# A two-pass graph layer in float32: another order of the opening's queues, and t turned once and copied

### What is the reference?

```python
h = jnp.maximum(_layernorm(x, axis=-1), 0.0)
u = par_u[0] * par_u[1] * (diag_u[:, None] * h[:2048] @ W_u) + h[:2048]
i = par_i[0] * par_i[1] * (diag_i[:, None] * h[2048:] @ W_i) + h[2048:]
e = jnp.concatenate([u, i], axis=0)
h2 = adj @ (adj.T @ e)
out = (h2 - mu) * jax.lax.rsqrt(var + LN_EPS) * ln_gamma + ln_beta + h   # mu, var: of each row of h2
return x + out
```

### What was edited?

Six things are changed together.

- The loads: x's units 3, 4 and 5 are issued on SyncE's queue between the first loads of the panels, the panels' loads come in another order, and `cols` of panel 1 comes after the five loads of panel 2.
- `centred` has four slots in place of two, so a unit's centring waits for the reader of an older unit only at unit 5.
- VectorE, ScalarE and TensorE have the units' work in another order, with steps of two or three units in flight.
- The scaling of `diag_s` is done by GpSimd instead of VectorE.
- TensorE's warm-up is four rounds at the start instead of three there and three after unit 1; the last first products are in the order panel 0 groups 2, 3, 4, then panel 1 groups 2, 3, 4, and `keep_t` of panel 0 is asked for as soon as panel 0 is complete.
- In every panel `t_sum` is 64 x 256 instead of 64 x 512; VectorE turns t into the first 32 partitions only (2 transposes instead of 8), and ScalarE makes the three rotated copies (6 copies, `spread_t`).

```diff
@@ sync
+            load_x(0)
+            sp.dma_start(smalls[:], small).then_inc(s_small, 16)
+            load_natural(0, 0)
+            load_x(3)
+            load_natural(1, 0)
+            load_x(4)
+            load_x(5)
+            for m in (1, 2):
                 for g in range(2):
                     load_natural(g, m)
             for g in range(2):
-                load_cols(g)
+                for m in (3, 4):
+                    load_natural(g, m)
+            load_cols(0)
             for g in range(2, PANELS):
...
                     load_natural(g, m)
+                if g == 2:
+                    load_cols(1)
                 sp.wait_ge(s_loaded_done, g - 1)
                 load_cols(g)
@@ scalar
+            def spread_t(g, a):
+
+                act.wait_ge(s_t_part, g + 1)
+                for q in range(1, QUADRANTS):
+                    part = t[Q * q:Q * (q + 1), a]
+                    nc.scalar.copy(part[:, :, 0:QUADRANTS - q], t[0:Q, a, :, q:QUADRANTS])
+                    last = nc.scalar.copy(part[:, :, QUADRANTS - q:QUADRANTS], t[0:Q, a, :, 0:q])
+                last.then_inc(s_t, 1)
...
             def step(g, a, half):
                 keep_t_high(g, a, firsts(g, GROUPS - 1))
+                spread_t(g, a)
@@ vector
-                low, high = (v.rearrange("p (b j) -> p b j", b=BLOCKS).unsqueeze(2).to_broadcast([D, BLOCKS, 2, P])
-                             for v in (t_acc[0:D, a, 0:WIDE], t_high[:]))
-                nc.vector.tensor_tensor(t_sum[:].rearrange("p b (n j) -> p b n j", n=2), low, high,
-                                        ALU.add).then_inc(s_t_sum, 1)
+                nc.vector.tensor_tensor(t_sum[:], t_acc[0:D, a, 0:WIDE], t_high[:], ALU.add).then_inc(s_t_sum, 1)
                 dve.wait_ge(s_t_sum, g + 1)
                 for d in range(D // Q):
-                    for q in range(QUADRANTS):
-                        last = nc.vector.transpose(t[Q * q:Q * (q + 1), a, :, :, Q * d:Q * (d + 1)],
-                                                   t_sum[Q * d:Q * (d + 1), :, Q * q:Q * q + P].rearrange(
-                                                       "p b (u j) -> p b u j", j=Q))
-                last.then_inc(s_t, 1)
+                    last = nc.vector.transpose(t[0:Q, a, :, :, Q * d:Q * (d + 1)],
+                                               t_sum[Q * d:Q * (d + 1), :].rearrange("p (b u j) -> p b u j", b=BLOCKS,
+                                                                                     j=Q))
+                last.then_inc(s_t_part, 1)
...
+            sum_squares(5)
+            turn_strips(0, 0, 0, 0)
+            deviation(5)
+            embed_part(4)
+            scale_by_diag(5)
+            embed(4)
+            embed_part(5)
+            embed(5)
+            turn_strips(0, 0, 0, 1)
+            keep_t(0, 0)
+            turn_strips(0, 0, 0, 2)
+            turn_strips(0, 0, 0, 3)
             for m in range(TURNED):
                 turn_strips(1, 1, 0, m)
+            keep_t(1, 1)
             middle_steps(dve, step)
@@ tensor
             weights(0)
+            turn_unit(2)
             weights(1)
-            warm(WARM_LATER)
+            weights(2)
             pe.wait_ge(s_e, 1)
             first(0, 0, 0, 0, range(2))
+            turn_unit(3)
             first(1, 1, 0, 0, range(2))
-            turn_unit(2)
+            turn_unit(4)
+            weights(3)
...
+            pe.wait_ge(s_e, 3)
+            first(0, 0, 0, 1)
+            turn_unit(5)
+            first(1, 1, 0, 1)
+            weights(4)
+            weights(5)
+            for m in (2, 3, 4):
                 pe.wait_ge(s_e, m + 2)
                 first(0, 0, 0, m)
-                turn_unit(m + 2)
-                first(1, 1, 0, m, range(2))
-                weights(m + 2)
-                if m == GROUPS - 3:
-                    turn_unit(m + 3)
-                first(1, 1, 0, m, range(2, HALF))
-            weights(LATER - 1)
-            pe.wait_ge(s_e, LATER - 1)
-            first(0, 0, 0, GROUPS - 2)
-            pe.wait_ge(s_e, LATER)
-            first(0, 0, 0, GROUPS - 1)
-            first(1, 1, 0, GROUPS - 2)
-            first(1, 1, 0, GROUPS - 1)
+            for m in (2, 3, 4):
+                first(1, 1, 0, m)
             second_loaded(0, 0, 0)
             second_strips(0, 0).then_inc(s_strips_done, 1)
```

More of the change, by code:

```diff
@@ L30 @@
 LATER = len(UNITS)
-WARM = 3
-WARM_LATER = 3
+WARM = 4
 LN_EPS = 1e-5
@@ L69, in gnn_layer @@
         idle = sb("idle", [P, 1])
-        centred = sb("centred", [P, 2, GT, D])
+        centred = sb("centred", [P, HALF, GT, D])
         squares = sb("squares", [P, 2, GT, D])
@@ L81, in gnn_layer @@
         t_high = sb("t_high", [D, WIDE])
-        t_sum = sb("t_sum", [D, BLOCKS, 2 * P])
+        t_sum = sb("t_sum", [D, WIDE])
         t = centred.rearrange("p a (b u) d -> p a b u d", b=BLOCKS)
@@ L117, in gnn_layer @@
         s_t_sum = sem("s_t_sum")
+        s_t_part = sem("s_t_part")
         s_t = sem("s_t")
@@ L144, in firsts_0 @@
             if g == 0:
-                return (1, 3, 5, 7, 8)[m]
-            return (2, 4, 6, 9, 10)[m]
+                return (1, 3, 5, 6, 7)[m]
+            return (2, 4, 8, 9, 10)[m]
         def out_bank(m):
@@ L171, in unit_bank, with centred_of @@
             return h_acc[:, u % GROUPS, 0:(hi - lo) * D]
+        def centred_of(u):
+            lo, hi = UNITS[u]
+            at = lo // GT % HALF
+            return centred[:, at, lo % GT:lo % GT + hi - lo]
         def by_tile(v):
@@ L180, in _, with load_x @@
         def _(sp):
-            sp.dma_start(xs[:, unit(0), :], x[:, unit(0), :]).then_inc(s_x[0], 16)
-            sp.dma_start(smalls[:], small).then_inc(s_small, 16)
+            def load_x(u):
+                sp.dma_start(xs[:, unit(u), :], x[:, unit(u), :]).then_inc(s_x[u], 16)
             def load_natural(g, m):
@@ L190, in load_cols @@
                              adj_cols[g]).then_inc(s_cols[g % 2], 16)
-            for m in range(GROUPS):
+            load_x(0)
[6 more added lines that the diff above has]
+            for m in (1, 2):
                 for g in range(2):
@@ L221, in _ @@
             nc.gpsimd.memset(centre[:], 0.0).then_inc(s_zero, 1)
+            pool.wait_ge(s_small, 16)
+            for n, (lo, hi) in enumerate(((0, N_USERS // P), (N_USERS // P, TILES))):
+                nc.gpsimd.tensor_scalar(diag_s[:, lo:hi], diag_s[:, lo:hi], par[:, n, 0:1], par[:, n, 1:2],
+                                        ALU.mult, ALU.mult).then_inc(s_scale, 1)
             for m in range(GROUPS):
@@ L226, in _ @@
                                         ALU.add).then_inc(s_res_part, 1)
-            pool.wait_ge(s_small, 16)
             for m in range(GROUPS):
@@ L247, in _ @@
         def _(act):
-            for u in range(1, LATER):
+            for u in (1, 2):
                 act.dma_start(xs[:, unit(u), :], x[:, unit(u), :]).then_inc(s_x[u], 16)
@@ L256, in square @@
                     act.wait_ge(s_var, u - 1)
-                nc.scalar.activation(of(squares, u), of(centred, u), ACT.Square).then_inc(s_squares, 1)
+                nc.scalar.activation(of(squares, u), centred_of(u), ACT.Square).then_inc(s_squares, 1)
             def std(n, tiles=GT):
@@ L276, in layer_input @@
                 for n, k in enumerate(range(*UNITS[u])):
-                    last = nc.scalar.activation(h_in[:, k], centred[:, u % 2, n], ACT.Relu,
+                    last = nc.scalar.activation(h_in[:, k], centred_of(u)[:, n], ACT.Relu,
                                                 scale=rstd[:, u % 2, n:n + 1])
@@ L285, in keep_t_high @@
                 nc.scalar.copy(t_high[:], t_acc[D:2 * D, a, 0:WIDE]).then_inc(s_t_high, 1)
+            def spread_t(g, a):
[5 more added lines that the diff above has]
+                last.then_inc(s_t, 1)
             def step(g, a, half):
                 keep_t_high(g, a, firsts(g, GROUPS - 1))
+                spread_t(g, a)
             square(0)
             positive(0)
+            std(0, 4)
             square(1)
-            std(0, 4)
+            layer_input(0)
             positive(1)
-            layer_input(0)
             std(1, 4)
             square(2)
+            positive(2)
             layer_input(1)
[L299 to L305, removed]
+            square(3)
+            std(2)
+            std(3)
+            positive(3)
+            square(4)
+            layer_input(2)
+            positive(4)
+            std(4)
+            layer_input(3)
+            square(5)
+            positive(5)
+            std(5)
+            layer_input(4)
+            layer_input(5)
             for g in range(2):
                 keep_t_high(g, g, firsts_0(g, GROUPS - 1))
+                spread_t(g, g)
             middle_steps(act, step)
@@ L337, in centre_rows @@
                 dve.wait_ge(s_total, u + 1)
-                if u >= 2:
-                    dve.wait_ge(s_h, u - 1)
```

(86 more changed lines are left out.)

### What does the profiler show before the change?

The page is one execution under the profiler, slowest core; times in us unless marked ns, Lnnn a source line. Parts: engine busy times, 40 slices in busy tenths (PEclk is TensorE's granted clock), DMA queues, the critical chain, the costliest instruction groups (busy, mean ns, idle before and its releaser), DMA issues.

```text
span 393.8 us, 9909 instructions
## 1 busy us (share of the span) xinstructions
PE 372.5 (95%) x4444; PEld 192.6 (49%) x4444; DVE 291.4 (74%) x327; ACT 31.5 (8%) x93; POOL 19.4 (5%) x26
## 2 busy tenths in 40 slices
PE   7776899999999999999999999999999999999991
PEld 3444445545364545546354554546454554536451
DVE  5558999977595959668595958769595957759347
ACT  4435000000000000000000000000000000000032
POOL 1000930000000000000000000000000000000013
PEclk9989999999999999999999999999999999999998
DMA  8999989989898797989788798979779897940003
GB/s 316 421 419 421 389 282 374 416 345 428 314 409 322 321 413 300 425 309 429 303 375 360 308 422 306 429 301 427 307 336 396 304 426 308 424 170 2 2 2 134
DMA packets 19023, 128.89 MB, mean 327 GB/s; under 512 B 2112, under 2 KB 2496, under 8 KB 3648
## 3 DMA queue, kind: packets, MB, share of 16 engines
q1 hardware_dynamic: 18288, 127.50, 80.0%
q10 hardware_dynamic: 720, 1.18, 0.8%
HBM read 127.36 MB, written 1.31 MB: 327 GB/s over the span
## 4 chain that ended last, share of the span: by engine, by line
PE 88%; DVE 6%; DMA 2%; issue 2%; ACT 1%; SPq 0%; DVEq 0%
PE t_acc L503 43%; PE h_acc L532 36%; PE h_acc L516 8%; DMA natural<-adj_rows 2%; DVE var L345 1%; DVE centred L395 1%; DVE scaled L457 1%; DVE scaled L453 1%; DVE e L370 1%; PE h_acc L491 1%; DVE e L364 1%; PE h_acc L480 0%; DVE strips L380 0%; ACT strips L277 0%; PE t_acc L560 0%
## 5 line engine op out<-in xcount | busy, mean ns | idle before, releaser
L380 DVE STREAM_TRANSPOSE strips<-natural 128x2048 f32<-128x2048 f32 x80 | 178.0, 2281 | 67.4 <-PE h_acc L532 67.4
L503 PE MATMUL t_acc<-natural,e 128*64 128x256 f32 x1600 | 180.7, 383 | 8.8 <-DVE e L370 6.8
L503 PEld LDWEIGHTS t_acc<-natural,e 128*64 128x64 f32 x1600 | 112.9, 138 | 80.8 <-issue 16.4
L532 PE MATMUL h_acc<-strips,centred 32*64 32x512 f32 x2560 | 142.2, 590 | 0.0
L532 PEld LDWEIGHTS h_acc<-strips,centred 32*64 32x64 f32 x2560 | 54.8, 132 | 85.6 <-issue 85.6
L395 DVE STREAM_TRANSPOSE centred<-t_sum 32x256 f32<-32x256 f32 x160 | 69.6, 435 | 2.6
L516 PE MATMUL h_acc<-cols,centred 128*64 128x512 f32 x160 | 37.9, 594 | 1.4 <-DVE centred L395 1.4
L285 ACT COPY t_high<-t_acc 64x256 f32<-64x256 f32 x20 | 7.4, 369 | 317.8 <-PE t_acc L503 317.8
L243 POOL TENSOR_TENSOR xs<-scaled,xs 128x512 f32<-128x512 f32 x4 | 5.1, 1270 | 331.7 <-DVE scaled L457 331.7
L516 PEld LDWEIGHTS h_acc<-cols,centred 128*64 128x64 f32 x160 | 11.3, 137 | 16.6 <-issue 14.0
L390 DVE TENSOR_TENSOR t_sum<-t_acc,t_high 64x512 f32<-64x512 f32 x20 | 13.6, 681 | 3.6 <-ACT t_high L285 3.5
(11 more groups left out here) (37 smaller groups left out, 51.7 us busy)
## 6 DMA issues: line engine op xcount, KB each, us to landing
natural<-adj_rows SPq DMA_DIRECT2D x100, 1024.0 KB, 10.9
cols<-adj_cols SPq DMA_DIRECT2D x20, 1024.0 KB, 4.9
out<-xs SPq DMA_DIRECT2D x5, 256.0 KB, 2.0
xs<-x ACTq DMA_DIRECT2D x4, 256.0 KB, 9.4
smalls<-small SPq DMA_DIRECT2D x1, 214.0 KB, 3.6
xs<-x ACTq DMA_DIRECT2D x1, 128.0 KB, 3.0
xs<-x SPq DMA_DIRECT2D x1, 128.0 KB, 2.8
```

What stands on the lines that cost most here:

```text
L380: nc.vector.transpose(strips[:, a, :, m].rearrange("p c t i -> p t c i"), natural[:, a, m].rearrange("p t (c j) -> p t c j", j=Q)).then_in ...
L503: last = nc.tensor.matmul(t_acc[D * s:D * (s + 1), a, 0:WIDE], e[:, GT * m + 2 * k + s, :], natural[:, a, m, HALF * s + k], start=(m == 0 ...
L532: last = nc.tensor.matmul(h_acc[D * s:D * (s + 1), q], t[part, a, b, u, :], rows, start=(isinstance(g, int) and g == 0 and b == 0 and u == 0),
```

### How long did it take before?

| what | before |
|---|---|
| time, median of 3 | 396.95 us (394.22 to 398.45) |
| profiled execution's own time | 395.67 us |
| its span | 393.8 us |
| TensorE busy | 372.5 us (95%) |
| VectorE busy | 291.4 us (74%) |
| ScalarE busy | 31.5 us (8%) |
| GpSimd busy | 19.4 us (5%) |
| read from HBM | 127.36 MB, 327 GB/s over the span |

### What happened to the run time?

New time over old: 0.9697, so faster.

The changed kernel takes 384.79 us (median of 4 runs, 384.57 to 386.0) against 397.7 us (394.22 to 399.41) for the kernel before in the runs beside it: ratio 0.9697, 95% interval 0.9647 to 0.9747, or 12.0 us less. The span of the profiled execution fell from 393.8 to 383.0 us.

What follows compares the result with a forecast made beforehand. TensorE was taken to set the time from the second product on strips, which would start at about 39.5 us instead of 48.6; those 9 us, less a little for handovers, gave 8.5 us and 388.5 us, range 385 to 392.5.

Steps and rivals of the forecast that it cites:

- the last e: Opening: VectorE's own work up to it about 22 us, x arriving near 5 us, so it may come at about 30 us.
- the start on the strips: Panel 0's second product: starts at about 39.5 us instead of 48.6 us.
- only the opening counts: From 48.59 us on TensorE sets the time; about 2.9 us a panel taken from VectorE is worth nothing there.
- ScalarE's six copies: In each panel, copies of t given to ScalarE: estimated at 2.5 us together, with no effect on the time.
- the wait for t before: Opening of the kernel before: TensorE's wait of about 4.8 us, to be hidden behind three groups of panel 1.
- the loads don't hold it up: Opening: loads of 13 MB at 420 GB/s end near 33 us and don't delay the first products, done at 37.5 us.
- The strips of panel 0: Opening: complete only near 39 us, so the product on strips starts at about 39.5 us.
- The sum: Whole kernel: 9 us won in the opening last to the end, less a little for waits at handovers: 8.5 us.
- handovers: After the opening: waits there take a little off the 9 us won, leaving 8.5 us.
- The way to the other side: Opening: fixed orders block one another or the granted clock falls to half for longer; 9 us go back, time 399 us.

### Why was the prediction right in its direction and short in its size?

The forecast was 388.5 us with a range from 385 to 392.5, and faster by over 1% at 0.88. Measured were 384.79 us, faster by 3%: at the lower end of the range, 0.2 us below it by the median. Direction and mechanism held; the gain was more than forecast, by terms that missed in both directions.

**The main cause.** The opening passes six units of rows from engine to engine, and in the kernel before each engine's queue held steps of the next unit behind waits for the last one. Taking the units' work ahead, with loads, t and the end of the opening left as they were, brought 9.0 us of the 12.0 us (387.03 us, ratio 0.9774, interval 0.9708 to 0.9841). The new loads and the new form of t put into the kernel before without it brought nothing clear of noise (396.68 us, ratio 0.997, interval 0.9929 to 1.0011). TensorE's order alone, the transposes of a unit put ahead of the wait for e, brought 5.2 us (392.08 us): in the kernel before unit 4 was centred at 21.35 us and transposed at 28.54 us. The last e moved from 39.8 us to 35.2 us with that alone, and to 25.5 us with the whole change; up to the start on the strips TensorE stood 12.9 us before and 4.5 us now. The other 3.8 us of the 9.0 us were not split: the order on VectorE and ScalarE, the four slots of `centred`, the scaling on GpSimd and the shorter warm-up stayed together.

**Right: only the opening counts.** The forecast said that from 48.59 us on TensorE sets the time, and that VectorE's saved 2.9 us a panel and ScalarE's copies are worth nothing there. In the kernel before, the changed one and six variants the time from the first second product on strips to the end is 345.1 or 345.2 us, and a panel takes 17.55 or 17.56 us with t made either way. ScalarE's six copies were estimated at 2.5 us; they take 0.51, 0.29, 0.40, 0.40, 0.30 and 0.50 us, 2.4 us together.

**Wrong: the wait for t before.** The forecast put it at 4.8 us and hid it behind three groups of panel 1. It took the end of panel 0's product (41.8 us) for the end of all first products. TensorE went on with panel 1 until 45.22 us and stood 1.4 us only, as the page before has it (L516: 1.4 us idle, ended by L395).

```profile
L516 PE MATMUL h_acc<-cols,centred 128*64 128x512 f32 x160 | 37.9, 594 | 1.4 <-DVE centred L395 1.4
```

So an early t could win 1.4 us at most in the kernel before, and with the new loads beside it nothing clear of noise was won.

**Mis-sized: the last e.** Forecast near 30 us: x near 5 us, 22 us of work on VectorE, and about 3 us for waits. Measured 25.5 us: VectorE starts on x at 3.5 us, works 20.1 us up to that e and waits 1.9 us. The 22 us were too many by the trace before as well, where VectorE works 25.1 us up to the last e with three block transposes in it, which leaves 20.5 us with one. Of these 4.5 us only 1.6 us reached the start on the strips: when the last e came, TensorE still had the product of the e before it ahead, which waited for a load and ran until 28.05 us.

**Wrong by 1.5 us: the loads don't hold it up.** The forecast had them end near 33 us. `cols` of panel 0 landed at 35.9 us. By then 14.05 MB had moved (10 us each at 316, 420 and 422 GB/s, 5.9 us at 419 GB/s), about 1 MB more than the 13 MB of the forecast; panel 2's first load, issued at 22.55 us, can be that 1 MB, but no run shows it. TensorE waited 0.7, 0.5 and 0.2 us for loads behind 25 us, so with the earlier e they cost 1.5 us; from 10 us to the start on the strips it was busy 26.4 of 27.9 us, and its own work is the larger limit. What the new order of loads is worth depends on what stands around it. Put back alone, the kernel took 388.76 us, 4.0 us more (3.5 us by the ratios to the kernel before); in its profiled execution 1.7 us of them are a slower TensorE clock behind the longer wait for the load. Put back together with the old t and the old order of the last first products, it took 387.03 us, 2.2 us more (3.0 us by the ratios). The strips of panel 0, forecast as the last at 39 us, were complete at 36.9 us (32.32 us and two of 2.28 us). They are the limit again when t is made with eight transposes: 386.77 us, 2.0 us more.

**The sum.** The start on the strips was forecast at 39.5 us and measured at 37.9 us: 10.7 us won instead of 9.1 us, and the forecast then took off 0.6 us for handovers that cost nothing. 10.8 us is the difference of the two spans. The medians differ by 12.9 us and the ratio gives 12.0 us, as the profiled execution of before, at 395.67 us, was 2 us faster than its median of 397.7 us. The timed executions show what goes with such 2 us. In 26 executions of the kernel before, timed beside the experiments, the mean granted clock lay between 0.981 and 0.996; the 12 with 0.990 or more (the profiled one has 0.991) have a mean span of 394.1 us, the 14 below it 396.3 us. The changed kernel's four have 0.988 to 0.995 and 382.8 to 384.2 us. So, by an estimate from these spans, the last 1 to 2 us of the gain go with the clock, to which the forecast's sum gave no gain.

**The way to the other side.** The forecast's loss was a clock at half for longer. It didn't come. In the profiled executions both openings have slow stretches: 0.83 from 20 to 30 us before, 0.88 from 0 to 10 us and 0.95 from 10 to 20 us in the changed kernel, 0.96 and 0.95 over the whole opening. What such a stretch costs shows in the kernel before: after TensorE stood 2.63 us for e, 16 matmuls took 3.37 us instead of 1.95 us, and filling two such waits with idle products brought 1.7 us (interval 0.2 to 3.3 us). The Trainium skill, page "TensorE: Matmul & The Clock Gate", Part 1, gives the array two states, 1.2 GHz when it is idle or cold and 2.4 GHz when it is busy. This trace agrees that the clock falls behind waits, but not behind each: after 2.94 us for the last e it stayed at 1.00.

### What carries over to other kernels?

Where units pass from engine to engine and back, follow one unit through all the queues, and look for the step that was ready long before it ran: here 7.2 us, behind a wait for the previous unit. Put that step ahead of the wait; one such move on one engine was worth 5.2 us. Read a wait for a result from the idle time of the waiting engine, not from the end of the work that made the result possible; and once a chain is shortened, look at what was slack beside it: the order of the loads and the new t won nothing clear of noise ahead of that move, and behind it either one put back alone cost time (4.0 and 2.0 us). Such prices don't add up: both put back together, with the order of the last products, cost 2.2 us (3.0 us by the ratios). A chain of waits that names a load of 27.4 us says which transfer ended last; the engine's own wait, here 0.24 us, says what it cost.

### What did the runs show of the hardware that was not expected?

- The granted clock fell after different waits in executions that do the same products. Behind waits of 2.9 us for the last e it stayed at 1.00 in the kernel before (48 matmuls in 5.40 us) and was 0.57 from 40 to 44 us in the kernel before with the new loads and the new t (6.98 us); with TensorE's order alone it was 0.57 from 36 to 40 us, and the 48 took 7.09 us:

```profile
35.26 7.09 PE L503 MATMUL t_acc<-natural,e 128*64 128x256 f32 x48 [2.94 <-DVE e L370]
```

The profile of one execution can so be off by about 1.6 us for each such wait.

- The changed kernel's runs lie within 1.4 us (384.57 to 386.0) and those of before beside it within 5.2 us (394.22 to 399.41). In the kernel before the slower executions have the lower mean granted clock (396.3 us of span below 0.990, 394.1 us from there on). That TensorE's shorter waits are what narrows the changed kernel's runs is not shown: with two waits filled the spread stayed at 3.9 us.
